# Two-layer kernel: the first attention residual of layer 0 is accumulated in PSUM and normalised from there

## The chip, the cores and the metric

The kernel runs on one core of one Trainium2 chip. The metric is device time in microseconds (us), the median of several runs. Inside the core, TensorE multiplies matrices into PSUM (eight banks of 128 partitions x 512 fp32), VectorE and ScalarE do elementwise work and read PSUM, GpSimd does small elementwise work and the indirect gathers, and SyncE issues the other transfers. Each engine takes its instructions in order and meets the others through semaphores.

## The reference, cut to what matters

Two transformer-like layers on 2 sequences of 512 tokens and 256 channels, all in fp32. Layer 0 is an RWKV attention and a mixture of 32 experts; layer 1 is another attention and another feed-forward block. Each block is wrapped alike. For layer 0's attention:

```
mod = silu(c) @ wmod                          # six rows of 256 per sequence: sa, ca, ga, sb, cb, gb
ga  = sign(ga) * max(|ga|, 0.25)              # the gate, floored in size
h   = layernorm(x) * (1 + ca) + sa
y   = sigmoid(r) * wkv(...)                   # from h
x   = x + ga * (y @ W_out.T)                  # the residual that the change touches
h2  = layernorm(x) * (1 + cb) + sb
x   = x + gb * moe(h2)                        # router, top 6 of 32 experts, shared expert
```

What matters here is the line with `ga` and the `layernorm` behind it: the gate is a vector over output channels, one for each sequence, and the new x has two readers: the LayerNorm of the expert block, and a DRAM buffer from which the last residual of layer 0 takes it up again.

## The kernel before, in words

Tokens lie in 8 tiles of 128, 4 (`TB`) to each sequence b; x is the SBUF tensor `X` of 128 x 8 x 256. The order of the work on each engine is written out by hand, one Python block for each engine, so that a step's place in its block is its place in that engine's queue.

Attention works on channels by time: units u = 0..3 are (sequence, half of the channels). VectorE runs `exponents(u)`, `sums(u)`, `outputs(u)`; `outputs(2b+1)` writes the last part of y for sequence b into `hT` and raises `yT_ready`. TensorE then projects: `project` (L518 to L524, matmul at L522) makes for each of 4 token tiles and each of 2 channel halves one 128x256 matmul with `wout` into two PSUM banks, (0, 1) for sequence 0 and (2, 3) for sequence 1. An fp32 matmul shows as two records. VectorE's `residual` (L1282 to L1294) multiplies the two banks by the gate row spread over the partitions (`modB0`, L1287, two instructions of 128x512) into SBUF and adds them to `X` (L1292, two more), raising `x_done`. `norm_stats` (L1260, one bn_stats for each tile) and `layer_norm` (L1262 to L1280) follow: aggregate, variance plus epsilon, GpSimd's power of -1/2 (`inverse_root`, L1143), then one tensor_scalar for each tile into `norm` (L1279). `layer_norm(2)` and `layer_norm(3)` are those behind this residual.

VectorE's order there (L1367 to L1396) is `sums(3)`, `residual` of sequence 0, its four bn_stats, `outputs(3)`, `layer_norm(2)`, `residual` of sequence 1, `layer_norm(3)` with its bn_stats, then for each sequence a scale and a shift of `norm` (L1394, L1396), which SyncE writes out as `h2_dram` for the gathers.

TensorE's order (L554 to L597): layer 1's modulation rows (L495), both projections, for each sequence eight transposes of `norm` into banks (0, 1) (L515) and the router's matmuls (L570), then the first half of the shared expert's first stage (L580), the ranking matmuls that need the routing mask (L601 to L606), and the second half of L580. ScalarE (`modulated`, L887) turns transposed tiles into `hT` with the modulation, and takes the sigmoid of the router's logits (L947). VectorE then selects the experts (L1404 to L1446), ranks the tokens and builds the gather lists up to `gidx` (L1521), which releases GpSimd's gathers (L1173) and with them the expert loop.

SyncE (L425 to L433) waits for `x_done` of a sequence and writes its `X` to `x1_dram`, waits for the sequence's h2 and writes it, in that order for both sequences, and when both writes of x have landed it loads the late expert weights (L433) over the memory in which `X` and `wout` lie. GpSimd's block before the gathers is: two inverse roots, `gate_rows` (L1148 to L1162, the gates' floor), two inverse roots. The gate rows go out to DRAM and come back spread over the partitions as `modB0` (L408, semaphore `modB_in[0]`).

## Time and profile before

| | us |
|---|---|
| median of 3 runs | 491.87 (491.0 to 492.24) |
| the profiled execution, its own time | 492.93 |
| its span, first to last instruction | 491.1 |
| mean granted TensorE clock | 0.921 of full speed |

The span is what the trace covers; the profiled execution's own time is 1.83 us longer, and the median of the runs is 1.06 us below it. The row of slices shows attention in the first fifth of the span, the expert loop from about 130 us to about 300 us, and layer 1 behind it.

### The profile page before, as it was taken

To read this page: it belongs to the slowest core of one execution; us is meant where nothing else is said; L and a number is where in the kernel's file an instruction comes from. 1 tells how busy PE (TensorE), PEld (TensorE's weight loads), DVE (VectorE), ACT (ScalarE), POOL (GpSimd) and SP (SyncE) were. 2 spreads that over 40 slices of the span, in tenths; PEclk is the share of its full clock that TensorE was granted. 3 is DMA by queue.
4 is the path that set the end of the run, shared out by engine and by line. 5 is a ranking of instruction groups with operands and counts; after the bars stand their busy time and mean duration, and the time that the engine had idled before them with its cause. 6 is when DMAs were issued, how large, how long until landed. Compare 5 with 4: busy or idle time off the path is not lost. (4 is left out here: it accounts for less than half of the span.)

```text
span 491.1 us, 5936 instructions
## 1 busy us (share of the span) xinstructions
PE 411.1 (84%) x1819; PEld 293.8 (60%) x1820; DVE 310.0 (63%) x726; ACT 191.6 (39%) x332; POOL 130.9 (27%) x143
## 2 busy tenths in 40 slices
PE   2888524598699999999998797389898999799995
PEld 0342123454477777777776536267676778688885
DVE  3489996879434444444443479868677956865432
ACT  2168670323222222222222144272696169422430
POOL 0160000000367777777777302000000000000000
PEclk9999775769799999999999989599999799899998
DMA  8309867395122333333337287700400000000101
GB/s 280 138 20 356 317 173 197 111 390 237 42 86 98 101 102 107 95 103 102 106 106 254 83 296 273 232 5 17 177 0 1 1 0 1 0 0 10 35 1 43
DMA packets 22878, 57.64 MB, mean 117 GB/s; under 512 B 3267, under 2 KB 14021, under 8 KB 21865
## 3 DMA queue, kind: packets, MB, share of 16 engines
q1 hardware_dynamic: 17432, 42.57, 25.4%
q0 software_dynamic: 5424, 14.82, 9.5%
q8 instruction: 10, 0.16, 0.2%
q14 instruction: 12, 0.09, 0.1%
HBM read 46.87 MB, written 10.51 MB: 117 GB/s over the span
## 5 line engine op out<-in xcount | busy, mean ns | idle before, releaser
L642 PE MATMUL bank<-arena,tile_mem 128*128 x224 | 76.8, 466 | 0.0
L1173 POOL DMA_INDIRECT tile_mem<-h_dram,gidx x57 | 55.4, 972 | 54.1 <-DVE gidx L1521 36.7
L1143 POOL TENSOR_TENSOR rstd<-ve,mhalf 128x4 f32<-128x4 f32 x8 | 8.1, 1015 | 212.6 <-DVE ve L1273 212.6
L1537 DVE TENSOR_TENSOR tile_mem<-tile_mem,bank 128x176 f32<-128x176 f32 x56 | 19.0, 338 | 68.7 <-ACT tile_mem L987 68.7
L1180 POOL DMA_INDIRECT y_dram<-norm,didx x56 | 55.3, 988 | 24.6 <-issue 13.4
L658 PE MATMUL bank<-arena,tile_mem 88*128 x224 | 57.7, 379 | 0.8 <-DVE tile_mem L1532 0.8
L658 PEld LDWEIGHTS bank<-arena,tile_mem 88*128 88x128 f32 x224 | 42.4, 190 | 15.8 <-issue 1.0
L738 PE MATMUL bank<-x_r,f_r 128*128 128x512 f32 x192 | 46.8, 404 | 4.3 <-DVE arena L1712 3.2
L642 PEld LDWEIGHTS bank<-arena,tile_mem 128*128 128x128 f32 x224 | 38.7, 193 | 12.1 <-issue 0.5
L738 PEld LDWEIGHTS bank<-x_r,f_r 128*128 128x128 f32 x192 | 36.6, 193 | 13.4 <-DVE arena L1712 3.7
L982 ACT ACTIVATE tile_mem<-bank 128x256 f32<-128x256 f32 x57 | 21.9, 384 | 51.4 <-PE bank L635 50.5
L738 PE MATMUL bank<-conv_r 128*128 128x512 f32 (+1 forms) x168 | 40.1, 395 | 1.3 <-ACT conv_r L1041 1.3
L987 ACT ACTIVATE tile_mem<-bank 128x176 f32<-128x176 f32 x56 | 17.8, 317 | 58.6 <-PE bank L642 58.6
L738 PEld LDWEIGHTS bank<-conv_r 128*128 128x128 f32 (+1 forms) x168 | 28.5, 170 | 11.8 <-issue 1.7
L1543 DVE COPY norm<-bank 128x256 f32<-128x256 f32 x56 | 23.8, 425 | 14.2 <-PE bank L658 13.6
L635 PE MATMUL bank<-con,tile_mem 128*128 128x128 f32 x114 | 23.0, 283 | 6.5 <-DMA tile_mem<-h_dram,gidx 6.2
L580 PE MATMUL bank<-hT,sh_mem 128*128 128x512 f32 (+1 forms) x48 | 27.1, 729 | 1.2 <-DVE norm L1543 1.2
L495 PE MATMUL bank<-arena,silc 128*2 128x512 f32 x24 | 15.2, 782 | 13.8 <-DMA arena<-wmod 8.7
L1532 DVE COPY tile_mem<-bank 88x256 f32<-88x256 f32 x56 | 23.6, 421 | 4.1 <-PE bank L650 3.6
L548 PE MATMUL bank<-hT,arena 128*128 128x512 f32 x48 | 21.9, 603 | 4.5 <-ACT arena L910 1.4
L635 PEld LDWEIGHTS bank<-con,tile_mem 128*128 128x128 f32 x114 | 15.9, 145 | 14.3 <-DMA tile_mem<-h_dram,gidx 7.6
L522 PE MATMUL bank<-arena,hT 128*128 128x256 f32 x32 | 11.1, 521 | 15.1 <-DVE hT L1365 15.1
(244 smaller groups left out, 708.9 us busy)
## 6 DMA issues: line engine op xcount, KB each, us to landing
arena<-w_gu SPq DMA_DIRECT2D x3, 2112.0 KB, 14.0
arena<-y_dram SPq DMA_DIRECT2D x8, 768.0 KB, 5.8
arena<-w_dn SPq DMA_DIRECT2D x4, 1408.0 KB
arena<-w_gu SPq DMA_DIRECT2D x2, 2464.0 KB, 16.4
arena<-w_f SPq DMA_DIRECT2D x6, 512.0 KB, 7.5
arena<-w_conv SPq DMA_DIRECT2D x5, 320.0 KB, 5.8
arena<-wmod SPq DMA_DIRECT2D x3, 512.0 KB, 8.4
arena<-wmod SPq DMA_DIRECT2D x2, 768.0 KB, 6.7
```

The lines of the kernel that those rows point to most:

```text
L548: mm = pe.matmul(bank[2 + 3 * c + i][:, :], rvk[:, k, m0:m0 + P], hT[:, k, b * S:(b + 1) * S], start=(k == 0), stop=(k == CT - 1))
L580: mm = pe.matmul(bank[2 + 2 * m + h][0:SH_ROWS[m], :], shgu[:, k, c0:c0 + SH_ROWS[m]], hT[:, k, b * S:(b + 1) * S], start=(k == 0), stop=( ...
L635: mm = pe.transpose(bank[r % 2][:, c * P:(c + 1) * P], xg[r][:, c * P:(c + 1) * P], ident)
L642: mm = pe.matmul(bank[2 + r % 2][:, 0:2 * M], xgT[r % 2][:, k * P:(k + 1) * P], gu[:, bass.ds(e[k], 2 * M)], start=(k == 0), stop=(k == CT ...
L658: mm = pe.matmul(bank[6 + r % 2][:, 0:C], hidT[r % 2][:, k * P:(k + 1) * P], dn[:, bass.ds(e[2 + k], C)], start=(k == 0), stop=(k == 1))
L738: mm = pe.matmul(dst, lhs, rhs, start=(i == 0 and k == 0), stop=(i == 2 and k == len(w[0]) - 1), skip_group_check=len(groups) > 1)
L982: act.activation(xgT[r % 2], bank[r % 2][:, 0:C], ACT.Copy).then_inc(xgT_ready, 1)
L1173: pool.indirect_dma_start(out=xg[j % 4], out_offset=None, in_=h2_dram, in_offset=bass.IndirectOffsetOnAxis(ap=gidx[:, j:j + 1].bitcast(U32 ...
L1180: pool.indirect_dma_start(out=y_dram, out_offset=bass.IndirectOffsetOnAxis(ap=didx[:, j:j + 1].bitcast(U32), axis=0), in_=yt[j % 4], in_of ...
L1532: dve.tensor_copy(hidT[r % 2], bank[4 + r % 2][0:MH, 0:2 * P]).then_inc(hidT_ready, 1)
L1537: tt(hid[r % 2], sil[r % 2], bank[2 + r % 2][:, M:2 * M], ALU.mult).then_inc(hid_ready, 1)
L1543: dve.tensor_copy(yt[r], bank[6 + r % 2][:, 0:C]).then_inc(y_ready, 1)
```

## The change

The sum of the residual moves into PSUM. TensorE first multiplies x by the identity into the banks (`preload_x`, four matmuls of 128x256 for each sequence, the first in each bank with the start flag), and then adds the projection onto it (`project`, no start flag). The gate is folded into the output weights: GpSimd makes for each sequence a copy of `wout` times the gate row (`gated_weights`, two products of 128 x 2 x 256 fp32, the second in place), behind `gate_rows` in its queue and behind a wait for `modB_in[0]`. `project` raises `half_done` after its second tile. `preload_x(1)` waits until unit 2 has left banks 2 and 3.

VectorE loses both `residual` calls of this layer. `sum_stats(b)` takes bn_stats from the banks, the first two tiles after `half_done`, the others after `proj_done`, and `layer_norm` 2 and 3 read the banks as well. ScalarE gets `keep_x(b)`: two copies of a bank each into `X`, which raise `x_done`; `keep_x(0)` stands before `modulated(2)`, `keep_x(1)` between `modulated(3)` and the sigmoid of the logits. The transposes of sequence 0 go to banks 5 and 7, those of sequence 1 to banks 0 and 1, and only the latter wait for `x_done`. The shared expert's first stage waits for both `x_done`. In layer 1 only the way in which a source is named changes.

```diff
--- before.py
+++ after.py
@@ -83,6 +83,8 @@
 
 SA, CA, GA, SB, CB, GB = range(6)
 MOD_BANKS = (2, 3, 4), (0, 1, 4)
+RES_BANKS = (0, 1), (2, 3)
+LN2_BANKS = (5, 7), (0, 1)
 
 
 RVK_ORDER = ([(c, i) for c in range(CT) for i in range(3)], [(c, i) for i in (0, 2, 1) for c in range(CT)])
@@ -235,7 +237,11 @@
         t1, t2, rz, mz = [[take(S) for _ in range(2)] for _ in range(4)]
         Bv = take(S)
         modg = take(3 * C)
-        sign0 = take(2 * C)[0:B, :].rearrange("p (h n) -> p h n", h=2)
+        wg_mem = take(2 * C)
+        sign0 = wg_mem[0:B, :].rearrange("p (h n) -> p h n", h=2)
+
+
+        wg = [wg_mem.rearrange("p (k n) -> p k n", k=CT), wout]
         wm0 = arena[:, DN0 - 6 * C * CT:DN0].rearrange("p (k n) -> p k n", k=CT)
 
 
@@ -326,6 +332,7 @@
         modg_ready = sem("modg_ready")
         yT_ready = sem("yT_ready")
         proj_done = sem("proj_done")
+        wg_ready, half_done = sem("wg_ready"), sem("half_done")
         x_done = sem("x_done")
         logit_done, score_ready = sem("logit_done"), sem("score_ready")
         mask_ready, rank_done = sem("mask_ready"), sem("rank_done")
@@ -515,12 +522,21 @@
                         mm = pe.transpose(bank[banks[c]][:, t * P:(t + 1) * P], norm[:, b * TB + t, c * P:(c + 1) * P], ident)
                     mm.then_inc(normT_done, 1)
 
-            def project(src, w, ks, b, rows, banks=(0, 1)):
+            def preload_x(b, banks):
 
                 for t in range(TB):
-                    for k in range(ks):
-                        mm = pe.matmul(bank[banks[t // 2]][:, (t % 2) * C:(t % 2 + 1) * C], src(k, t), w[0:rows[k], k, :],
-                                       start=(k == 0), stop=(k == ks - 1))
+                    pe.matmul(bank[banks[t // 2]][:, (t % 2) * C:(t % 2 + 1) * C], ident, X[:, b * TB + t, :],
+                              start=(t % 2 == 0), stop=False, skip_group_check=True)
+
+            def project(b, banks):
+
+                for t in range(TB):
+                    for k in range(CT):
+                        mm = pe.matmul(bank[banks[t // 2]][:, (t % 2) * C:(t % 2 + 1) * C],
+                                       hT[:, k, b * S + t * P:b * S + (t + 1) * P], wg[b][:, k, :],
+                                       start=False, stop=(k == CT - 1), skip_group_check=True)
+                    if t == 1:
+                        mm.then_inc(half_done, 1)
                 mm.then_inc(proj_done, 1)
 
             pe.wait_ge(par_in, 32)
@@ -548,21 +564,22 @@
                         mm = pe.matmul(bank[2 + 3 * c + i][:, :], rvk[:, k, m0:m0 + P],
                                        hT[:, k, b * S:(b + 1) * S], start=(k == 0), stop=(k == CT - 1))
                     mm.then_inc(rvk_done, 1)
-            pe.wait_ge(wout_in, 16)
-
-
             pe.wait_ge(hT_ready, CT * B)
             mod_rows(1, range(3))
             for b in range(B):
                 if b:
                     mod_cols((SA, CA, SB, CB), modrow1, 6, 4)
+                    pe.wait_ge(exparg_ready, 3 * CT * b + 3)
+                    pe.wait_ge(v_used, CT * b + 1)
                 else:
                     pe.wait_ge(modrow_ready, 5)
+                preload_x(b, RES_BANKS[b])
+                pe.wait_ge(wg_ready, b + 1)
                 pe.wait_ge(yT_ready, CT * (b + 1))
-                project(lambda k, t: hT[:, k, b * S + t * P:b * S + (t + 1) * P], wout, CT, b, [P] * CT, ((0, 1), (2, 3))[b])
+                project(b, RES_BANKS[b])
             pe.wait_ge(route_in, 32)
             for b in range(B):
-                transposes(B + b, b, (x_done, b + 1))
+                transposes(B + b, b, (x_done, b) if b else None, LN2_BANKS[b])
 
                 pe.wait_ge(hT_ready, CT * (B + b + 1))
                 for t in range(b * TB, (b + 1) * TB):
@@ -592,7 +609,7 @@
                     mm.then_inc(shy_done, 1)
 
             pe.wait_ge(sh_in, 32)
-            pe.wait_ge(yT_ready, CT * B)
+            pe.wait_ge(x_done, B)
             pe.wait_ge(modcol_ready, 3)
             shared_in(0, range(3))
 
@@ -884,7 +901,7 @@
                 for c in range(CT):
                     act.wait_ge(normT_done, CT * n + c + 1)
                     dst = hT[:, c, b * S:(b + 1) * S]
-                    act.activation(dst, bank[c][:, :], ACT.Identity, bias=modcol[:, layer, CT * sh + c, b:b + 1],
+                    act.activation(dst, bank[banks[c]][:, :], ACT.Identity, bias=modcol[:, layer, CT * sh + c, b:b + 1],
                                    scale=modcol[:, layer, CT * sc + c, b:b + 1]).then_inc(hT_ready, 1)
 
             def exps(u):
@@ -941,8 +958,19 @@
                 act.activation(dst[:, w * sh:w * (sh + 1)], bank[4][:, w * sh:w * (sh + 1)], ACT.Copy)
                 ins = act.activation(dst[:, w * sc:w * (sc + 1)], bank[4][:, w * sc:w * (sc + 1)], ACT.Identity, bias=1.0)
             ins.then_inc(modcol_ready, 1)
-            modulated(2, 0, 0, SB, CB)
-            modulated(3, 1, 0, SB, CB)
+
+            def keep_x(b):
+
+                act.wait_ge(norm_ready, B + b + 1)
+                for h in range(2):
+                    t0 = b * TB + 2 * h
+                    ins = act.activation(X[:, t0:t0 + 2, :].rearrange("p t c -> p (t c)"), bank[RES_BANKS[b][h]][:, :], ACT.Copy)
+                ins.then_inc(x_done, 1)
+
+            keep_x(0)
+            modulated(2, 0, 0, SB, CB, LN2_BANKS[0])
+            modulated(3, 1, 0, SB, CB, LN2_BANKS[1])
+            keep_x(1)
             act.wait_ge(logit_done, 1)
             act.activation(scores[:, :, :].rearrange("p t e -> p (t e)"), bank[6][:, 0:NT * E], ACT.Sigmoid)\
                .then_inc(score_ready, 1)
@@ -1161,8 +1189,20 @@
                 settle()
                 pool.tensor_tensor(g, g, sign0, ALU.mult).then_inc(modg_ready, 1)
 
+            def gated_weights():
+
+                pool.wait_ge(wout_in, 16)
+                pool.wait_ge(modg_ready, 2)
+                pool.wait_ge(modB_in[0], 16 * 4 * B)
+                for b in range(B):
+                    if b:
+                        pool.wait_ge(wg_ready, b)
+                    pool.tensor_tensor(wg[b], wout, modB0[:, b, 0:C].unsqueeze(1).to_broadcast([P, CT, C]), ALU.mult)\
+                        .then_inc(wg_ready, 1)
+
             pool.wait_ge(modrow_ready, 3)
             gate_rows()
+            gated_weights()
             for n in range(B, 2 * B):
                 inverse_root(n)
 
@@ -1257,7 +1297,27 @@
 
             def norm_stats(t, src):
 
-                step(dve.bn_stats(out=stats[:, t, :], in_=src[:, t, :]))
+                step(dve.bn_stats(out=stats[:, t, :], in_=src(t)))
+
+            def x0(t):
+
+                return X[:, t, :]
+
+            def x_sum(t):
+
+                b, i = divmod(t, TB)
+                return bank[RES_BANKS[b][i // 2]][:, (i % 2) * C:(i % 2 + 1) * C]
+
+            def x2(t):
+
+                return X2[:, t, :]
+
+            def sum_stats(b):
+
+                for t in range(TB):
+                    if t % 2 == 0:
+                        dve.wait_ge((half_done, proj_done)[t // 2], b + 1)
+                    norm_stats(b * TB + t, x_sum)
 
             def layer_norm(n, src, stats_done=False):
 
@@ -1276,7 +1336,7 @@
                     dve.wait_ge(normT_done, CT * (n - B + 1))
                 dve.wait_ge(rstd_ready, n + 1)
                 for t in tiles:
-                    ins = ts_(norm[:, t, :], src[:, t, :], mv[:, t, 0:1], rstd[:, t:t + 1], ALU.subtract, ALU.mult)
+                    ins = ts_(norm[:, t, :], src(t), mv[:, t, 0:1], rstd[:, t:t + 1], ALU.subtract, ALU.mult)
                 ins.then_inc(norm_ready, 1)
 
             def residual(x, b, gate, done, free, tmp, banks=(0, 1)):
...
@@ -1375,18 +1435,13 @@
             exponents(3)
             outputs(2)
             sums(3)
-            tmp0 = [t1[0], t2[0]]
-            dve.wait_ge(yT_ready, CT * B - 1)
+            sum_stats(0)
+            outputs(3)
+            layer_norm(2, x_sum, stats_done=True)
+            sum_stats(1)
+            layer_norm(3, x_sum, stats_done=True)
+
             dve.wait_ge(modB_in[0], 16 * 4 * B)
-            residual(X, 0, modB0[:, 0, 0:C], 1, 1, tmp0)
-            for t in range(TB):
-                norm_stats(t, X)
-            outputs(3)
-            layer_norm(2, X, stats_done=True)
-            dve.wait_ge(yT_ready, CT * B)
-            residual(X, 1, modB0[:, 1, 0:C], 2, 2, tmp0, (2, 3))
-            layer_norm(3, X)
-
             for b in range(B):
                 dve.wait_ge(normT_done, CT * (B + b + 1))
                 v = norm[:, b * TB:(b + 1) * TB, :]
...
```

## Rows read from the trace of the kernel before

**Rows 1.** Timeline (start, length, engine, line, operation), residual of sequence 0.

```profile
59.63 4.66 PE L522 MATMUL bank<-arena,hT 128*128 128x256 f32 x16
73.20 1.28 DVE L1287 TENSOR_TENSOR arena<-bank,tile_mem 128x512 f32<-128x512 f32 x2
74.52 1.29 DVE L1292 TENSOR_TENSOR arena<-arena 128x512 f32<-128x512 f32 x2
79.96 6.41 PE L522 MATMUL bank<-arena,hT 128*128 128x256 f32 x16 [15.09 <-DVE hT L1365]
```

**Rows 2.** Timeline from the second projection's end to the routing scores.

```profile
86.21 1.04 PE L515 MATMUL bank<-con,norm 128*128 128x128 f32 x8
86.48 1.29 DVE L1287 TENSOR_TENSOR arena<-bank,tile_mem 128x512 f32<-128x512 f32 x2 [3.48 <-PE bank L522]
88.41 1.97 PE L570 MATMUL bank<-router,hT 128*128 128x32 f32 x16 [1.16 <-ACT hT L887]
89.13 1.40 DVE L1260 BATCH_NORM_STATS2 stats<-arena 128x6 f32<-128x256 f32 x4
92.35 1.38 DVE L1279 TENSOR_SCALAR norm<-arena,mv,rstd 128x256 f32<-128x256 f32 x4 [1.20 <-POOL rstd L1143]
93.65 1.22 DVE L1394 TENSOR_TENSOR norm<-norm,tile_mem 128x1024 f32<-128x1024 f32 x1
93.79 1.97 PE L515 MATMUL bank<-con,norm 128*128 128x128 f32 x8 [3.41 <-DVE norm L1279]
96.59 1.28 ACT L947 ACT_TABLE_LOAD   x1
96.62 3.62 PE L570 MATMUL bank<-router,hT 128*128 128x32 f32 x16 [0.87 <-ACT hT L887]
100.70 0.43 DVE L1404 TENSOR_TENSOR tile_mem<-scores,cbias 128x256 f32<-128x256 f32 x1 [1.93 <-ACT scores L947]
```

**Rows 3.** Timeline of the routing stage, up to the first gather.

```profile
100.06 8.31 PE L580 MATMUL bank<-hT,sh_mem 128*128 128x512 f32 x12
108.61 0.29 DVE L1446 CAST mask<-mask 128x256 bf16<-128x256 f32 x1
109.68 5.40 PE L580 MATMUL bank<-hT,sh_mem 128*128 128x512 f32 x12
115.58 0.68 DVE L1454 TENSOR_TENSOR tile_mem<-tile_mem,bank 96x512 f32<-96x512 f32 x1
128.94 1.22 POOL L1173 DMA_INDIRECT tile_mem<-h_dram,gidx  x1 [36.69 <-DVE gidx L1521]
```

**Rows 4.** Two lines' instructions: duration ns min/median/max, first and last start.

```profile
L1162 POOL TENSOR_TENSOR arena<-arena x1: 1642/1642/1642, 31.4 to 31.4; 2x512 f32<-2x512 f32 x1
L1326 DVE TENSOR_TENSOR arena<-arena x4: 691/692/694, 27.9 to 62.1; 128x512 f32<-128x512 f32 x4
```

**Rows 5.** Timeline: SyncE's last issue of a spread gate row.

```profile
37.57 0.43 SPq L408 DMA_DIRECT2D gb<-modg_dram  x1
```

**Rows 6.** DMA issues: KB each, median us from issue to landing.

```profile
gb<-modg_dram SPq DMA_DIRECT2D x2, 128.0 KB, 3.6
```

**Rows 7.** As rows 4: scalings from PSUM and from SBUF.

```profile
L1674 DVE TENSOR_SCALAR hT<-bank,modcol x2: 802/803/804, 404.9 to 405.7; 128x512 f32<-128x512 f32 x2
L1254 DVE TENSOR_SCALAR tile_mem<-tile_mem x2: 419/419/419, 360.4 to 444.4; 128x512 f32<-128x512 f32 x2
L1279 DVE TENSOR_SCALAR norm<-arena,mv,rstd x32: 402/410/687, 8.6 to 443.0; 128x256 f32<-128x256 f32 x32
```

**Rows 8.** As rows 4: ScalarE's copy of a PSUM bank into SBUF.

```profile
L967 ACT ACTIVATE norm<-bank x4: 577/590/597, 125.8 to 301.3; 128x512 f32<-128x512 f32 x4
```

**Rows 9.** Windows: stretch, us, PE busy, ...; granted TensorE clock third from the end.

```profile
92.50:93.00 0.50, 0.00 (x0) 0.00 (x0) 0.50 (x2) 0.00 (x0) 0.00 (x0) 0.50 0.05 16
99.50:105.50 6.00, 6.00 (x11) 2.90 (x11) 4.49 (x36) 1.97 (x3) 0.00 (x0) 0.50 1.00 362
```

**Rows 10.** Timeline: SyncE's issue of the late expert weights.

```profile
100.49 1.30 SPq L433 DMA_DIRECT2D arena<-w_gu  x3
```

More of the change, by code:

```diff
@@ L1304, in _ @@
                 if b == 0:
-                    layer_norm(0, X)
+                    layer_norm(0, x0)
                     row_copies(range(1))
@@ L1309, in _ @@
                     row_copies(range(1, 3))
-                    layer_norm(1, X)
+                    layer_norm(1, x0)
                     mod_cols(0, ((SB, CB),), 1)
@@ L1720, in _ @@
             combine(0, 1)
-            norm_stats(0, X2)
-            norm_stats(1, X2)
+            norm_stats(0, x2)
+            norm_stats(1, x2)
             combine(2)
-            norm_stats(2, X2)
+            norm_stats(2, x2)
             combine(3)
-            norm_stats(3, X2)
-            layer_norm(4, X2, stats_done=True)
+            norm_stats(3, x2)
+            layer_norm(4, x2, stats_done=True)
             weight_low(convl, convw, convh, (conv_high, 1), conv_low)
@@ L1730, in _ @@
             combine(4)
-            norm_stats(4, X2)
+            norm_stats(4, x2)
             hidden_low(0)
@@ L1734, in _ @@
             combine(5)
-            norm_stats(5, X2)
+            norm_stats(5, x2)
             combine(6, 7)
-            norm_stats(6, X2)
-            norm_stats(7, X2)
-            layer_norm(5, X2, stats_done=True)
+            norm_stats(6, x2)
+            norm_stats(7, x2)
+            layer_norm(5, x2, stats_done=True)
             dve.tensor_copy(hsl[64:65, 2, :], par[64:65, P_ZERO:P_ZERO + 1].to_broadcast([1, S]))
@@ L1755, in _ @@
             residual(X2, 0, ga1[:, 0, :], 3, 3, tmp1)
-            layer_norm(6, X2)
+            layer_norm(6, x2)
             conv_low_part(1)
@@ L1771, in _ @@
             ffn_hidden(0, other_sequence)
-            layer_norm(7, X2)
+            layer_norm(7, x2)
             gate_floor1(gb1, 32 * B)
```

## The prediction

> **What bounds the kernel now.** I read the chain that ended last first; it covers only the end of layer 1, so it says nothing of this stage. Then the row of slices, to find the stage (the fifth to the tenth slice), then the timeline from 45 us to 130 us, which is the view that decides, and the lines' durations for the prices. The reader is to see three things. VectorE is the bound up to the last piece of y: its instructions stand back to back, and the two residual instructions of sequence 0 [rows 1] lie between `sums(3)` and `outputs(3)`, so that the second projection, which waits for `outputs(3)` alone (15.09 us idle), waits for them too. From the second projection on, everything is one chain: projection to 86.4, residual 86.48 to 89.13, bn_stats, GpSimd's root, `norm` done at 93.73, transposes, router, scores, L1404 at 100.70 [rows 2]. Behind it VectorE alone carries selection and ranking up to the gather at 128.94, with TensorE close behind it [rows 3]. The expert loop cannot start before that gather and nothing in it depends on the absolute time. So a microsecond taken from this chain is a microsecond of the whole, as long as nothing else becomes late.
>
> **The change part by part.**
>
> *TensorE's added work* is 8 matmuls of 128x256. Eight such calls took 4.66 us where the clock rose on the way and 6.41 us mostly at half speed [rows 1], so four cost 2.3 to 3.2 us. Sequence 0: they start where the first projection started, 59.63, and push its end from 64.3 to at most 67.5; VectorE asks for those banks at 73.2. Sequence 1: they follow at once and end by 71; the second projection starts after 77. Cost nothing, with 2 us or more of cover. Queued behind them is only the second projection.
>
> *GpSimd's two products* of 128x512 (two inputs). The widest product in the trace is 2x512 and took 1.64 us [rows 4]; I take the same for 128 partitions, 3.3 us for both. They start when the spread gate rows have landed: last issue at 37.57 [rows 5], 3.6 us to landing [rows 6], so 41 us. Ready at 43 and 45, asked for at about 62 and 77. The cover is 17 us for the first; if each took ten times as long, 16 us, they would end at 57 and 73, still in time. Behind them in GpSimd's queue is only the root for `layer_norm(2)`, at about 78.
>
> What they may cost is VectorE's speed beside them. L1326 reads two SBUF tensors; its four instances, the second of them under GpSimd's product at 31.4, took 691 to 694 ns [rows 4]: no loss. L1279 ran beside GpSimd's gate rows at 23.6 and its longest instance is 687 ns against 410 [rows 7]: a loss of 0.28 us. Bounds: nothing, or about five VectorE instructions under 3.3 us losing 0.28 us each, 1.4 us. Between 41 and 45 VectorE runs products of two tensors and scans, so I take nothing.
> The Trainium skill (SBUF, "Who interferes with whom") says that a VectorE instruction with two SBUF inputs contends with a GpSimd instruction that reads SBUF. The trace does not bear it out on VectorE's side for L1326; by the rule the sum would be up to 1.4 us worse.
>
> *The residual of sequence 0* leaves VectorE: 73.20 to 75.81, 2.61 us [rows 1]. Its four bn_stats stay in place and read banks that have been ready for 5 us or more. By the timeline the inverse that `outputs(3)` needs is ready just when the bn_stats end, so nothing is late there: `outputs(3)` and the second projection come 2.61 us sooner, 77.35 to 83.8.
>
> *The residual of sequence 1*: 86.48 to 89.13, 2.65 us [rows 2], is on the chain and goes. Of the four bn_stats (1.40 us [rows 2]) two run after `half_done` while TensorE makes the second half: 0.70 us more. `layer_norm(2)` ends at about 80.9 and the first half is done at about 80.8, so VectorE is free for them.
>
> *LayerNorm from PSUM.* L1674, a tensor_scalar with two pointer scalars from PSUM, took 803 ns for 512 elements; L1279, the same from SBUF, 410 ns for 256; L1254, in SBUF, 419 ns for 512 [rows 7]. What 256 elements less are worth I take from the two ways in which the trace handles 512: 0.69 us (L1326 [rows 4]) and 0.42 us (L1254), 0.27 us apart. L1674 less 0.27 leaves 0.53 us for 256 from PSUM, about 0.12 us more than 0.41. Four on the chain in `layer_norm(3)`: 0.5 us lost; bounds 0 and 1.0 us. bn_stats from PSUM is not in the trace; bounds 0 and the same 0.13 us each, two on the chain; I take 0.
> The Trainium skill (VectorE: DVE Perf Modes, "Why PSUM operands drop a tier") says that an fp32 operand in PSUM holds VectorE to one element a cycle, where a tensor_scalar in SBUF gets two. The durations agree with it. By a sum in which the source made no difference the change would gain 0.5 us more.
>
> Together: 2.61 + 2.65 + 0.70 - 0.50 = 5.46 us sooner; `norm` of sequence 1 is done at 88.3 in place of 93.73.
>
> *ScalarE's copies*, 0.59 us each [rows 8], 1.1 to 1.2 us for two. `keep_x(0)` runs at 81 to 82, and `modulated(2)` behind it has its first transposes at 84.5: free. `keep_x(1)` stands between `modulated(3)` and the table load and sigmoid of the scores; the router's matmuls run beside it. If the router takes 3.62 us [rows 2], the copies (1.1) and the table load (1.28) fit into it: free. If it is quicker, ScalarE ends last; that is in the next step.
>
> *TensorE's clock in the transposes and the router.* The eight transposes and the sixteen router records of sequence 0 took 1.04 and 1.97 us, those of sequence 1 1.97 and 3.62 us [rows 2]: between them TensorE stood idle for 3.4 us and the clock fell to half speed [rows 9]. Now the router of sequence 0 ends at about 88.0 and the transposes of sequence 1 start at 88.3: no gap. I take them at full speed. From the start of those transposes to L1404 it was 6.91 us. Now: 2.20 us to the router's start (88.41 less 86.21) and 1.97 us of router make 4.2 us; ScalarE: its `hT` writes end at about 2.15, copies to 3.3, table load to 4.6, sigmoid and L1404 at 5.0; VectorE's h2 work, four instructions of 1.22 us from 93.65 before [rows 2], ends at 5.0 as well. Gain 1.9 us, not 2.7, since `keep_x(1)` is now last. L1404 comes at 93.4, 7.3 us sooner.
>
> *What is given back.* The first half of the shared expert took 8.31 us, mostly at half speed (0.50 from 99.5 to 105.5 [rows 9]), and ended at 108.37, 0.5 us before the mask at 108.90; so the ranking and the second half (5.40 us) found a clock at full speed [rows 3]. Now it starts at 92.5 with the clock up, ends at about 97.7, and the mask comes at 93.4 + 8.2 = 101.6. TensorE stands idle for 3.9 us, longer than the 3.3 us after which it was at half speed before. Then the ranking costs 0.5 us more, and the second half, 5.1 us of work at full speed, takes about 7.3 us: 4.1 us at half speed, until the clock rises 5.5 us after TensorE took up work again (in the second projection it rose 5.5 us after the start, so that only the last of its 6.41 us was at full speed), and 3.1 us at full. VectorE wants its last part 6.7 us after the mask (115.58 less 108.90) and has it at about 8.7: 2.0 us lost. Bounds: 0 (clock stays) and 5.0 us (half speed to the end: 0.5 + 10.3 us from the mask's ranking on).
>
> *SyncE.* `x_done` of sequence 0 moves from 75.8 to 82, behind it the h2 write, which now waits for 90.8: free. `x_done` of sequence 1 comes at about 91.6, and the late weights are issued at about 95.5 in place of 100.49 [rows 10], 5 us sooner; at 14 us to landing they are there long before the first gather.
>
> **Sum**: 5.46 + 1.9 - 2.0 = 5.4 us. Against the profiled execution, 492.93 us: 487.5 us; the median is 1.06 us below it, 491.87 us: 486.5 us.
>
> **The rivals.**
> (a) *The clock stays up through the wait for the mask* (or the idle time there is shorter): nothing is given back, 7.3 us, 484.6 us. For it: the clock also stayed up over gaps of 1.2 us; against it: the gap is 3.9 us.
> (b) *The clock is down for the router of sequence 1 after all.* Then that chain keeps its 6.91 us, the first half of the shared expert is slow as before, ends just before the mask, and the second half finds full speed: 5.46 us, 486.4 us. Same time by another way.
> (c) *TensorE stays at half speed through the second half*: 5.46 + 1.9 - 5.0 = 2.4 us, 489.5 us.
> (d) *Slower: GpSimd's products hold VectorE.* If GpSimd's time went by partitions, each product might take 13 us (eight times the row), and if VectorE's instructions beside it all ran as L1279's worst (687 in place of 410), it would lose 10.5 of 26 us, on the chain before `outputs(3)`: 5.4 gained, 10.5 lost, 497.0 us. It turns the sign from about 6.7 us for each product. Against it: L1326 kept its 0.69 us beside GpSimd, and 2x512 already took 1.64 us, which looks like time by elements in a partition.
> (e) *The chain is not what it seems*, a transfer or wait behind the scores holds the first gather where it is: no change, 491.9 us. Against it: every instruction from 100.70 to 128.94 hangs on the one before, and the late weights have over 10 us.
>
> **Chances.** Forecast, with (b), which gives the same time: 0.58; (a) 0.20; (c) 0.13; (d) 0.03; (e) 0.06. The time is 486.5 us. The range takes in (a) with 1 us for scatter and for LayerNorm and bn_stats at their better bound, and (c) with little beyond it: 483.6 to 489.8 us. 0.3% of 491.87 us is 1.5 us, about what a measurement can tell from no change; (a), (b), (c) and the forecast all lie beyond it: faster 0.91, same 0.06, slower 0.03.
>
> **What would show it.** In the changed profile: no L1287 and L1292 between 70 and 90 us; the second projection starting at 77.3, not 79.96; two bn_stats before its end; the scaling in `layer_norm` at 0.53 us each; `norm` of sequence 1 at 88.3; its transposes at 1.04 us and its router at 1.97 us; the sigmoid of the scores right behind a table load that follows two copies; the first half of the shared expert in about 5.2 us, an idle TensorE of 4 us and a slow clock behind it; VectorE idle 2 us ahead of its last shared product; the first gather at about 123.5. GpSimd's products longer than 7 us, or VectorE's instructions at 41 to 45 us longer than 0.69 us, would make me wrong, and so would a late-weight load that ends after the gathers.

## The result

The changed kernel takes 489.39 us (median of 20 runs, 485.96 to 494.23), the kernel before 491.96 us (median of 20, of which one took 616.1 us). The ratio, which leaves out the slow runs of both, is 0.9951 with a 95% interval of 0.9928 to 0.9974, so the change saves 2.4 us, between 1.3 and 3.5 us. Forecast were 5.4 us. The sign, the place and the range were right; the size was less than half.

Both profiled executions begin the stage at the same moment (the scan of `exponents(0)` at 26.65 and 26.63 us), so their times can be laid side by side. First VectorE and GpSimd in the changed kernel at 41 to 47 us, the instructions of `sums(1)` (start, length, engine, line, operation):

```profile
41.51 1.20 DVE L1401 TENSOR_TENSOR_SCAN arena<-arena 128x512 f32<-128x512 f32 x1
42.52 2.93 POOL L1200 TENSOR_TENSOR arena<-arena,tile_mem 128x512 f32<-128x512 f32 x2 [9.51 <-DMA gb<-modg_dram]
42.81 1.53 DVE L1404 TENSOR_TENSOR arena<-arena 128x512 f32<-128x512 f32 x1
44.26 1.75 DVE L1405 TENSOR_TENSOR arena<-arena 128x512 f32<-128x512 f32 x1
46.04 0.69 DVE L1407 TENSOR_TENSOR arena<-arena 128x512 f32<-128x512 f32 x1
```

The reader is to see 1.53 and 1.75 us for two products of 128x512 that take 0.69 us in the kernel before, while GpSimd's two products run (42.52 to 45.45). The instruction after them is back at 0.69 us. That is 1.9 us of VectorE's chain, and it was forecast at nothing.

The rest of the stage, same view of the changed kernel:

```profile
75.09 1.42 DVE L1300 BATCH_NORM_STATS2 stats<-bank 128x6 f32<-128x256 f32 x4
79.38 6.63 PE L535 MATMUL bank<-arena,hT 128*128 128x256 f32 x16 [9.91 <-DVE hT L1425]
86.05 0.76 DVE L1300 BATCH_NORM_STATS2 stats<-bank 128x6 f32<-128x256 f32 x2 [2.12 <-PE bank L535]
88.62 1.90 DVE L1339 TENSOR_SCALAR norm<-bank,mv,rstd 128x256 f32<-128x256 f32 x4 [1.19 <-POOL rstd L1171]
90.58 1.09 PE L522 MATMUL bank<-con,norm 128*128 128x128 f32 x8 [0.56 <-DVE norm L1339]
92.77 3.62 PE L587 MATMUL bank<-router,hT 128*128 128x32 f32 x16 [1.10 <-ACT hT L904]
96.85 0.43 DVE L1459 TENSOR_TENSOR tile_mem<-scores,cbias 128x256 f32<-128x256 f32 x1 [1.29 <-ACT scores L975]
```

Against [rows 1, 2]: the residual instructions are gone, the four bn_stats of sequence 0 follow `sums(3)`, the second projection starts at 79.38 in place of 79.96, two bn_stats stand behind its end in place of two residual pairs and four bn_stats, and `norm` of sequence 1 ends at 90.52 in place of 93.73. Its transposes are at full speed (1.09 us against 1.97), the second router is not (3.62 us as before). L1459, the first line of the selection, starts at 96.85, 3.85 us sooner than its counterpart (100.70).

Then the routing stage of the changed kernel, which answers to [rows 3]:

```profile
96.21 6.77 PE L597 MATMUL bank<-hT,sh_mem 128*128 128x512 f32 x12
104.75 0.29 DVE L1501 CAST mask<-mask 128x256 bf16<-128x256 f32 x1
105.10 0.28 PE L618 MATMUL bank<-mask,tri 128*128 128x256 bf16 x1 [2.12 <-DVE mask L1501]
105.82 7.08 PE L597 MATMUL bank<-hT,sh_mem 128*128 128x512 f32 x12
109.61 0.69 DVE L1509 TENSOR_TENSOR tile_mem<-tile_mem,bank 128x512 f32<-128x512 f32 x1 [1.67 <-PE bank L597]
113.41 0.68 DVE L1509 TENSOR_TENSOR tile_mem<-tile_mem,bank 96x512 f32<-96x512 f32 x1
126.76 1.22 POOL L1213 DMA_INDIRECT tile_mem<-h_dram,gidx  x1 [38.25 <-DVE gidx L1576]
```

The mask is 3.86 us sooner, the first gather 2.18 us (126.76 against 128.94). In between, the shared expert's second half takes 7.08 us in place of 5.40, and VectorE waits 1.67 us for TensorE at L1509. The granted clock (third from the end of each line) says why:

```profile
92.50:98.00 5.50, 5.23 (x18) 4.25 (x19) 3.96 (x10) 2.86 (x5) 0.00 (x0) 0.50 0.77 274
99.00:105.00 6.00, 3.98 (x10) 1.47 (x8) 5.73 (x55) 1.88 (x2) 0.00 (x0) 1.00 0.96 359
106.00:109.00 3.00, 3.00 (x4) 1.26 (x5) 1.78 (x9) 0.33 (x1) 0.00 (x0) 0.50 1.01 434
109.50:115.00 5.50, 4.34 (x13) 1.85 (x12) 5.18 (x19) 1.60 (x3) 0.00 (x0) 1.00 1.02 436
```

TensorE finished the first half at 102.98 and stood idle until the mask at 105.10. By stretches of 0.1 us the clock rose at 99.0, was still up when TensorE took up work again, fell at 105.8 and rose again at 109.2. In the kernel before the first half ended 0.6 us ahead of the ranking and the clock stayed up.

What the two scalings cost, the same view as [rows 7], of the changed kernel:

```profile
L1339 DVE TENSOR_SCALAR norm<-bank,mv,rstd x8: 534/535/544, 80.9 to 90.0; 128x256 f32<-128x256 f32 x8
L1300 DVE BATCH_NORM_STATS2 stats<-bank x8: 414/416/433, 75.1 to 86.4; 128x6 f32<-128x256 f32 x8
```

From PSUM 0.535 us against 0.41 from SBUF, as estimated (0.53); bn_stats from PSUM costs nothing (0.416 against 0.41).

A table by stage follows, worked out from the timelines of all kernels. Its marks are starts and ends on VectorE: the scan of `exponents(0)`, the scan of `exponents(2)`, the end of the last y, the end of `norm` of sequence 1, the start of the selection, the end of the mask, the end of the gather list.

```
us                        before  after  doubled timed  four   both   fill   fill2  before  before
                                         (e9)    (e4)   (e3)   (e5)   (e8)   (e10)  +prod   +fill
                                                                                    (e2)    (e11)
exponents(0) to (2)        22.09  24.01  25.53   22.10  23.97  22.09  22.09  22.10  24.11   22.09
to the last y              31.16  28.59  28.60   28.72  28.34  28.51  28.53  28.73  31.14   31.16
to norm of sequence 1      13.83  11.29  10.57   10.63   9.88  11.02  11.11  10.62  12.84   14.02
to the selection            6.97   6.33   6.32    6.33   6.89   6.33   4.95   4.95   6.97    4.96
to the mask                 8.20   8.19   8.20    8.19   8.20   8.18   8.19   8.19   8.20    8.18
to the gather list         19.73  21.42  19.73   19.73  21.51  20.68  22.00  19.78  19.74   19.73
sum                       101.98  99.83  98.95   95.70  98.79  96.81  96.87  94.37 103.00  100.14
```

The sum fell by 2.15 us from before to after, and the measured gain is 2.4 us: the stage is enough to account for the effect. Behind it the profiled executions differ. From the first gather to the last scatter the twelve profiles take 151.7 to 155.2 us, the kernel before 151.8, the changed kernel's two profiles (the second is e6) 153.2 and 155.2. Two executions of one kernel thus lie 2.0 us apart there; whether the change has any part in it is not shown. It is one reason why the profiled spans (491.2 and 491.1 us) show no gain where the medians do.

### The profile page after: what moved, and what is told of

Its sections match the earlier page's. It is cut to its first block and busy times, and to the rows that moved or that the text cites. A ratio compares the mean times of both kernels' runs of the same rounds, so it can differ in the third digit from the quotient of the medians.

```text
span 491.2 us, 5968 instructions
## 1 busy us (share of the span) xinstructions
PE 415.0 (84%) x1835; PEld 296.1 (60%) x1836; DVE 308.1 (63%) x718; ACT 193.7 (39%) x336; POOL 134.1 (27%) x145
## 5 line engine op out<-in xcount | busy, mean ns | idle before, releaser
L755 PE MATMUL bank<-x_r,f_r 128*128 128x512 f32 x192 | 48.0, 411 | 4.3 <-DVE arena L1767 3.3
L564 PE MATMUL bank<-hT,arena 128*128 128x512 f32 x48 | 23.3, 635 | 6.4 <-DVE arena L1408 2.7
L597 PE MATMUL bank<-hT,sh_mem 128*128 128x512 f32 (+1 forms) x48 | 25.8, 700 | 1.2 <-DVE norm L1598 1.2
L667 PE MATMUL bank<-con,tile_mem 128*88 128x128 f32 x112 | 21.6, 275 | 0.8 <-issue 0.5
```

The source lines that it names most:

```text
L564: mm = pe.matmul(bank[2 + 3 * c + i][:, :], rvk[:, k, m0:m0 + P], hT[:, k, b * S:(b + 1) * S], start=(k == 0), stop=(k == CT - 1))
L597: mm = pe.matmul(bank[2 + 2 * m + h][0:SH_ROWS[m], :], shgu[:, k, c0:c0 + SH_ROWS[m]], hT[:, k, b * S:(b + 1) * S], start=(k == 0), stop=( ...
L667: mm = pe.transpose(bank[4 + r % 2][0:MH, k * P:(k + 1) * P], hid[r % 2][:, k * MH:(k + 1) * MH], ident)
L755: mm = pe.matmul(dst, lhs, rhs, start=(i == 0 and k == 0), stop=(i == 2 and k == len(w[0]) - 1), skip_group_check=len(groups) > 1)
```

## The experiments

Theory H: a GpSimd product that reads SBUF and a VectorE instruction with two SBUF inputs exclude each other, and the 1.9 us come from there. Theory C: the rest of the missing gain is TensorE's clock, once in the second router and once behind the wait for the mask. The rival to H is a loss from another cause (moved memory, the transfers); the rival to C is TensorE's queue.

**e2, the products alone, in the kernel before.**

```diff
@@ kernel before, GpSimd, behind gate_rows() @@
+            pool.wait_ge(modB_in[0], 16 * 4 * B)
+            for b in range(B):
+                pool.tensor_tensor(wg0, wout, <gate row b>, ALU.mult).then_inc(modg_ready, 1)
+                pool.wait_ge(modg_ready, 3 + b)
```

> The kernel before, with GpSimd's two products of 128x512 added at the place they have in the changed kernel (their result is read by nobody). Theory H (GpSimd's product and a VectorE instruction with two SBUF inputs exclude each other): VectorE's two products at L1344 and L1345 take about 1.5 and 1.75 us in place of 0.69, the first gather moves from 128.9 to about 130.8 us, and the whole is 1.9 us slower (0.4%). Rival N (the long VectorE instructions in the changed kernel have another cause, such as the moved memory or the transfers): those instructions stay at 0.69 us and the time does not move.

Timeline of this kernel:

```profile
40.48 0.69 DVE L1353 TENSOR_TENSOR arena<-arena 128x512 f32<-128x512 f32 x1
40.75 3.21 POOL L1172 TENSOR_TENSOR arena<-arena,tile_mem 128x512 f32<-128x512 f32 x2 [10.07 <-DMA gb<-modg_dram]
41.09 1.75 DVE L1354 TENSOR_TENSOR arena<-arena 128x512 f32<-128x512 f32 x1
42.87 1.63 DVE L1356 TENSOR_TENSOR arena<-arena 128x512 f32<-128x512 f32 x1
44.43 0.68 DVE L1357 TENSOR_TENSOR arena<-arena,bank 128x512 f32<-128x512 f32 x1
```

The product at 40.48 had begun before GpSimd's and kept its 0.69 us; the next two waited. The stage from `exponents(0)` to `exponents(2)` is 24.11 us against 22.09: 2.0 us lost by the products alone. Which two instructions are hit differs from the changed kernel, the sum does not. The whole did not move (ratio 1.0001, 0.9968 to 1.0033): in this execution the clock rose earlier in the second projection (5.43 us against 6.41), and 1 us of net loss lies inside the interval. A loss of 1.9 us of the whole, as forecast, does not, so that part of the forecast failed. The stage speaks for H; the time alone would not have.

**e9, twice the products.** The changed kernel with the first product made three times.

```diff
+                for i in range(2):
+                    pool.tensor_tensor(wg[0], wout, <gate row 0>, ALU.mult).then_inc(modg_ready, 1)
+                    pool.wait_ge(modg_ready, 3 + i)
                 for b in range(B):
```

> The changed kernel, with GpSimd's first product made three times, so that four products of 128x512 stand where two stood. Theory H (while a GpSimd product runs, a VectorE instruction with two SBUF inputs waits for it): the two more products hold VectorE for up to 1.9 us more, mostly at the two-SBUF products of sums(1) and of outputs(0); from the start of exponents(0) to that of exponents(2) it takes 25.5 to 26 us, against 24.0 in the changed kernel and 22.1 before, and the time rises by 1.5 to 2 us. Rival F (VectorE loses a fixed 1.9 us at this place, whatever GpSimd's work): 24.0 us and no more time.

```profile
42.94 0.69 DVE L1408 TENSOR_TENSOR arena<-arena 128x512 f32<-128x512 f32 x1
42.99 3.42 POOL L1198 TENSOR_TENSOR arena<-arena,tile_mem 128x512 f32<-128x512 f32 x2 [9.86 <-DMA gb<-modg_dram]
43.54 1.75 DVE L1409 TENSOR_TENSOR arena<-arena 128x512 f32<-128x512 f32 x1
45.33 1.63 DVE L1411 TENSOR_TENSOR arena<-arena 128x512 f32<-128x512 f32 x1
46.50 3.27 POOL L1204 TENSOR_TENSOR arena<-arena,tile_mem 128x512 f32<-128x512 f32 x2
46.89 0.68 DVE L1412 TENSOR_TENSOR arena<-arena,bank 128x512 f32<-128x512 f32 x1
47.60 1.05 DVE L1414 TENSOR_TENSOR arena<-arena 128x512 f32<-128x512 f32 x1
48.57 1.75 DVE L1422 TENSOR_TENSOR arena<-arena 128x512 f32<-128x512 f32 x1
```

The stage takes 25.53 us, 3.4 us more than without products and 1.5 us more than with two. The third product is partly free: it runs beside L1412 (46.89, 0.68 us), which reads one input from PSUM. The loss goes with GpSimd's work and spares the instruction with a single SBUF input, so it is no fixed loss: the rival F falls. The time (0.9951, 0.9919 to 0.9984) did not rise by 1.5 us as forecast. In the profiled execution the last stage took 19.73 us where the changed kernel's took 21.42, which makes up for the loss; whether it did so in the other executions is not shown.

**e4 and e7, the products moved.** In `gated_weights` GpSimd waits until the products fall beside instructions most of which read PSUM. Run twice (e7 is the same kernel).

```diff
                     if b:
                         pool.wait_ge(wg_ready, b)
+                        pool.wait_ge(exparg_ready, 7)   # for the second product
+                    else:
+                        pool.wait_ge(yT_ready, 1)       # for the first product
```

> The changed kernel, with GpSimd's products moved: the first waits for the first piece of y (outputs(0) done), the second also for the first exponent argument of unit 2, so that they run beside VectorE's scan and the instructions of exponents(2), of which only one reads two SBUF tensors. Theory H: the 1.9 us lost at 42 to 46 us is gone, at most 0.5 us is lost at 51 to 54 us; the second projection starts at about 77.9 in place of 79.4, and the first gather comes 1.4 to 1.9 us sooner, unless the stage behind gives it back by a clock that falls. Rival N: the loss stays or moves along undiminished.

> The kernel with the timed products once more, for its time and for how steady its stages are. Theory: from exponents(0) to exponents(2) 22.1 us again, and from the last y to norm of sequence 1 between 9.9 and 11.4 us; from the mask to the gather list 19.7 us where the clock stays up, up to 21.5 us where it falls. The time is 0.985 to 0.992 of before.

Timeline of e4:

```profile
46.62 1.22 DVE L1386 TENSOR_TENSOR_SCAN arena<-wneg,bank 128x512 f32<-128x512 f32 x1
46.87 1.26 POOL L1203 TENSOR_TENSOR arena<-arena,tile_mem 128x512 f32<-128x512 f32 x1 [15.97 <-DVE hT L1428]
47.87 0.81 DVE L1389 TENSOR_TENSOR arena<-arena 128x512 f32<-128x512 f32 x1
48.60 0.68 DVE L1390 TENSOR_TENSOR arena<-bank,arena 128x512 f32<-128x512 f32 x1
48.83 1.26 POOL L1203 TENSOR_TENSOR arena<-arena,tile_mem 128x512 f32<-128x512 f32 x1 [0.69 <-DVE arena L1389]
49.20 0.73 DVE L1391 SCALAR_TENSOR_TENSOR arena<-bank,par,arena 128x512 f32<-128x512 f32 x1
49.86 0.78 DVE L1421 TENSOR_TENSOR arena<-arena 128x512 f32<-128x512 f32 x1
```

The same two products take 1.26 us each, and VectorE loses 0.12 us at 47.87 and 0.1 us at 49.86, the two instructions with two SBUF inputs; the scan and the products with a PSUM input beside GpSimd are at their usual length. The first stage is back at 22.10 us and the whole at 0.9883 (0.9841 to 0.9926), the second time 0.9879 (0.9852 to 0.9905): about 6 us faster than before. Against the changed kernel that is 3.5 us by its first ratio (0.9951) and 2.3 us by that of e6 (0.9926), which was measured beside e7. H stands. By the stages e4 is 4.1 us shorter than the changed kernel; 1.9 of these are H's, 0.7 lie around the second projection (5.97 us against 6.63), and 1.7 in the last stage, which took 19.73 us in both executions. There the clock stayed up from 97.2 us to the gather list. Nothing was edited at that place, and e9, whose products were not moved, took 19.73 us as well: that gain comes with the clock (theory C), not with the placing of the products.

**e3 and e5, one more part of the shared expert ahead of the ranking**, in the changed kernel and with the timed products.

```diff
-            shared_in(0, range(3))
+            shared_in(0, range(4))
...
-            shared_in(0, range(3, 2 * SHT))
+            shared_in(0, range(4, 2 * SHT))
```

> The changed kernel, with four in place of three of the shared expert's six first-stage parts ahead of the ranking matmuls, so that TensorE is busy until just before the mask. Theory C (the second half is late because the clock falls while TensorE waits for the mask): the clock stays up, VectorE's 1.67 us wait ahead of its second shared product goes, and the first gather comes 1.5 to 2 us sooner than in the changed kernel (126.8 in its profile). Rival M (VectorE waits because TensorE simply has that part queued behind the ranking, whatever the clock): the same wait goes too, but the clock is down behind the mask as before and the last product then waits in its place; gain under 0.5 us. Rival R: the fourth part delays the ranking by more than it saves, no gain.

> Both edits of the two kernels before together. If H and C hold and add up, the first gather comes at about 123.3 us, 3.3 us sooner than in the changed kernel and 5.5 us sooner than in the kernel before, and the median is about 486.2 us, or 0.989 of before. If one eats the other (with the stage earlier, TensorE waits longer for the mask even with four parts), about 1.5 us less than that.

TensorE in e3:

```profile
95.00 9.18 PE L597 MATMUL bank<-hT,sh_mem 128*128 128x512 f32 x16
104.02 0.27 PE L618 MATMUL bank<-mask,tri 128*128 128x256 bf16 x1
104.73 3.65 PE L597 MATMUL bank<-hT,sh_mem 128*96 128x512 f32 x8
111.32 1.56 PE L605 MATMUL bank<-sh_mem,tile_mem 128*128 128x256 f32 x6 [2.86 <-DVE tile_mem L1509]
115.04 2.91 PE L605 MATMUL bank<-sh_mem,tile_mem 128*128 128x256 f32 x6
```

The clock did stay up through the mask, and VectorE's wait of 1.67 us is gone. But TensorE now runs out of work behind the second half, at 108.45, and stands idle to 111.32; the clock falls at 112.9, and the last matmuls ahead of the gather list run on a slow TensorE (2.91 us for six records of L605, which took 1.54 in the changed kernel). The stage is 21.51 us, as slow as without the edit. In e5 the four parts took 10.05 us and ended behind the mask: the ranking began 1.35 us after VectorE's last instruction of the mask, in e4 0.35 us after it; the stage took 20.68 us, 0.95 more than in e4. So in e3 the idle time only moved, in e5 rival R came true. The forecast for e3 was wrong in its mechanism (its first gather came 1.0 us sooner, counted from `exponents(0)`, but by a second projection of 5.22 us). That for e5 was near in the numbers (0.989 of before, and a first gather 3.3 us sooner than in the changed kernel, where 3.0 was measured), but with the timed products alone it was 4.1 us, so the edit made e4 slower there instead of adding its part. In time e3 is 0.9914 (0.9878 to 0.9949) and e5 0.9905 (0.987 to 0.9941), neither to be told from the kernel it was made of.

**e8, e10 and e11, the idle time filled.** Matmuls whose result nobody reads (fillers) keep TensorE at work: e8 (on e4) around the router; e10 also ahead of the ranking; e11 puts both into the kernel before (three fillers behind the first router, since its idle time is longer).

```diff
+            pe.wait_ge(sh_in, 32)             # waits that else stand behind the router
+            pe.wait_ge(modcol_ready, 3)
+            def fill(n, to=4):
+                pe.matmul(bank[to][:, 0:n], ident, shgu[:, 0, 0:n], start=True, stop=True)
             for b in range(B):
                 transposes(...)
+                fill(512)
...                                       # behind the router's matmuls of sequence 0
+                fill(256)
...                                       # e10 and e11 only
             shared_in(0, range(3))
+            for _ in range(4):
+                fill(512, 1)
```

> The kernel with the timed products, and with three matmuls added whose result nobody reads, in TensorE's idle time around the router: 512 columns behind the transposes of either sequence, 256 behind the router's matmuls of sequence 0. Theory C1 (the clock falls ahead of the second router because TensorE has too little to do there): the clock stays up, the second router takes 1.97 us in place of 3.62, and from the end of norm of sequence 1 to L1404's line it takes about 5.2 us in place of 6.3; the first half of the shared expert takes about 5.4 us in place of 8.1, and then TensorE waits longer for the mask, so the clock may fall there and give the 1.1 us back. Rival C2: the clock falls all the same, since the router's own narrow matmuls do not hold it, and the time stays as it was.

> The kernel with timed products and fillers around the router, and with four more matmuls of 512 columns whose result nobody reads, between the first half of the shared expert and the ranking, where TensorE was idle for 3.75 us before the mask. Theory C: the clock stays up through the wait, the second half takes 5.4 us in place of 7.45, and from the mask to the gather list it takes 19.7 us in place of 22.0; from exponents(0) to the gather list 94.6 us in place of 96.9, and the whole is 1 us faster than with the timed products alone (95.7 us there). Rival Q: the stage is 22 us for another reason (TensorE's queue behind the ranking), and nothing is gained.

> The kernel before, with the same fillers (behind the transposes, three of 512 columns behind the router of sequence 0, four ahead of the ranking). It asks how much of the last kernel is owed to the clock alone, without the change. Theory C: the second router takes 1.97 us, the first half of the shared expert 5.4, the scores come 1.6 us sooner and the mask with them, nothing is given back: 1.5 to 2 us faster than before. Rival G: the clock gains nothing here, since VectorE's h2 work takes 5.1 us behind norm of sequence 1 anyway and the fillers in the queue hold the transposes up; no change.

TensorE in e8, then in e10:

```profile
88.69 1.97 PE L595 MATMUL bank<-router,hT 128*128 128x32 f32 x16 [0.24 <-ACT hT L914]
90.50 5.40 PE L607 MATMUL bank<-hT,sh_mem 128*128 128x512 f32 x12
99.64 0.39 PE L628 MATMUL bank<-mask,tri 128*128 128x256 bf16 x1 [3.75 <-DVE mask L1514]
100.84 7.45 PE L607 MATMUL bank<-hT,sh_mem 128*128 128x512 f32 x12
```

```profile
90.60 1.97 PE L595 MATMUL bank<-router,hT 128*128 128x32 f32 x16 [0.24 <-ACT hT L916]
92.41 5.40 PE L607 MATMUL bank<-hT,sh_mem 128*128 128x512 f32 x12
97.64 3.60 PE L586 MATMUL bank<-sh_mem,con 128*128 128x512 f32 x8
101.56 0.28 PE L630 MATMUL bank<-mask,tri 128*128 128x256 bf16 x1 [0.32 <-DVE mask L1516]
102.28 5.40 PE L607 MATMUL bank<-hT,sh_mem 128*128 128x512 f32 x12
```

In e8 the second router takes 1.97 us and the selection comes 1.38 us sooner (4.95 against 6.33). Then TensorE waits 3.75 us for the mask, the second half takes 7.45 us, and the last stage 22.00 us: all is given back, and more. In e10 that wait is filled and the second half is at 5.40 us again, the stage at 19.78. The four fillers are the only edit between the two, so for this stage C is shown by one profile of each, and its rivals fall. The clock of all runs agrees: the mean granted clock is 0.943 to 0.950 in e10's six runs, 0.937 to 0.943 in e8's. From `exponents(0)` to the gather list it is 94.37 us, 7.6 us less than before and 5.5 less than in the changed kernel. The whole does not follow: e8 0.9868 (0.9836 to 0.9899), e10 0.9874 (0.9837 to 0.9912), e7 0.9879. e8's stage is 1.1 us longer than e7's and 2.5 us longer than e10's, and neither shows in the times. The forecast that e10 would gain 1 us on the whole was not borne out, and I claim no gain for the fillers beyond the stage in this kernel. In the profiles a part is lost behind the stage: from the first gather to the last scatter e8 took 151.7 us, e10 153.5; why is open.

In e11 the fillers bring the kernel before 1.84 us in the stage (6.97 to 4.96 us to the selection, nothing given back), ratio 0.9947 (0.9912 to 0.9982): as much as the whole change brought, with none of it. That the two gains add up is shown by the stages in part (1.3 us from e4 to e10) and not by the times.

**e6, the changed kernel again.**

> The changed kernel once more. Theory: 24.0 us from exponents(0) to exponents(2) in every profile, since it follows from the order of the queues; the 21.4 us from the mask to the gather list is a matter of when the clock falls and may come out anywhere from 19.7 to 21.5. The time is 0.993 to 0.997 of before. If the stage from the mask is 21.4 us again, the loss there belongs to the change; if it is 19.7, it belonged to the one profiled execution.

Ratio 0.9926 (0.9898 to 0.9955). Its stages are 24.11, 28.46, 11.23, 6.32, 8.20 and 21.39 us, all six within 0.15 us of the first profile. VectorE's first product started at 42.91, ahead of GpSimd's at 43.03, and kept its 0.69 us; the next two took 1.75 and 1.63, as in e2. So neither the 1.9 us nor the 1.7 us were the accident of one execution. But both profiled executions were among the longest of this kernel (493.42 and 493.19 us, medians 489.11 and 489.39), and those of e4 and e7 were the shortest of theirs. That the last stage takes 21.4 us in a typical execution of the changed kernel is therefore not shown.

## Why the prediction was wrong

By its own steps, forecast and measured, in us against before:

| step | forecast | measured |
|---|---|---|
| residual of sequence 0 off VectorE | -2.61 | -2.57 |
| GpSimd's products beside VectorE | 0 (bound +1.4) | +1.92 |
| residual and half of bn_stats of sequence 1, less PSUM's price | -2.85 | -2.54 |
| clock in transposes and router | -1.9 | -0.64 |
| given back behind the mask | +2.0 | +1.69 |
| sum | -5.4 | -2.14 |

*The step that failed* is the second: "I take nothing". 1.9 of the 3.2 missing microseconds are there. The reading behind it was wrong in a way worth seeing. L1326 kept its 0.69 us beside GpSimd [rows 4], but by the timeline it had started at 27.89 and 31.20 and GpSimd's products (L1158, L1162) at 28.05 and 31.38: VectorE was first both times. e2 shows the same pair of cases in one place: the instruction that started at 40.48, ahead of GpSimd, took 0.69 us, the next two 1.75 and 1.63. So the row did not test the case that the change made. The Trainium skill (SBUF, "Who interferes with whom") says both halves, that two SBUF inputs contend with a GpSimd instruction that reads SBUF, and that the order of issue decides who blocks; the prediction cited the first and set it aside on a row that the second explains. The traces agree with both, with 0.69 us where VectorE was first and up to 1.75 us where it was not. The bound of 1.4 us was too small as well: it took the loss per instruction from L1279's worst (0.28 us), where a blocked instruction waits for the rest of a GpSimd product, up to 1.1 us here. The cover given for the products' length (17 us) was right and beside the point: the price is not when they end but what runs beside them. Rival (d) named this mechanism, but with a price by partitions (13 us each) that the trace refutes: 1.26 us each in e4.

*The clock in the router* is the second miss, 1.3 us. The transposes were at full speed as forecast (1.09 us). The router was not: the clock fell at about 92.2, inside a gap of 1.10 us and behind one of 0.56 us, although TensorE was recorded as busy for 2.91 of the 4 us before. The forecast took the absence of a long gap as enough; in each of the nine profiles without fillers the second router took 3.6 us, in the three with them 1.97.

*The rest held.* Both residuals, the overlap of two bn_stats, LayerNorm's 0.5 us from PSUM, GpSimd's and TensorE's added work finding room, `keep_x(0)` and the late weights costing nothing, and the wait behind the mask: the forecast 2.0 us were 1.7, though by a gap of 2.1 us, not 3.9, since the first half ran partly slow, and with a clock that rose 4.1 us after TensorE had taken up work again, not 5.5. The 0.3 us in the third line lie in the second projection, which took 6.63 us against 6.41 and started 0.1 us later behind the last y; from its end to `norm` of sequence 1 it is 4.51 us against 7.36, the 2.85 us of the forecast.

Rival (c) (2.4 us saved, 489.5 us) came closest in time, but not by its mechanism: TensorE was not at half speed to the end of the second half. (a) did not happen here and (b) only in part; the last stage of e4, e7 and e9 (19.73 us each) is what (b) described: a slow router and a slow first half (8.1 us against 6.77), which ended 0.7 to 0.8 us before the ranking and left the clock up. So the 1.7 us hang on when the clock rises in the first half, and that differs between executions of nearly the same kernel.

What stays open: why the clock fell and rose where it did. In the runs with fillers in the gaps of 0.56 to 1.2 us around the router it stayed up there, and with the 3.75 us ahead of the ranking filled it stayed up there too; how much of either would have done is not shown. Nor was it tried to fold the gates in on another engine; with the timed products some 0.2 us is left there.

## What to carry to other kernels

Work moved to an idle GpSimd is not free when it reads SBUF beside a busy VectorE: list what VectorE runs in that stretch, count the instructions with two SBUF inputs, and place the GpSimd work with semaphores beside those that read PSUM. Here two waits were worth 1.9 us of the stage, and the kernel with them is about 6 us faster than before, where the change alone was 2.4 (by the stages 1.7 us of the difference are the clock's). When a row of the trace is to clear an overlap of suspicion, look who started first. And where TensorE is not the bound, a gain ahead of it can lengthen its idle time and come partly back as a slow clock in the next stretch in which TensorE is needed, as 1.7 us did here; look at what it does between the place of the gain and that stretch, and try what filling it brings.

## What the runs showed of the hardware

- GpSimd's fp32 product of 128x512 with two SBUF inputs took 1.26 us beside VectorE instructions of which most read PSUM (e4) and 1.27 to 1.76 us beside those with two SBUF inputs (after, e2, e9); a product of 2x512 had taken 1.64 us, so its time does not go by partitions.
- A VectorE product of 128x512 with two SBUF inputs (0.69 us) took up to 1.75 us when GpSimd's had begun first and ran on beside it, 0.81 us when GpSimd's was near its end (e4); with one input in PSUM it stayed at 0.68 us.
- A bn_stats of 128x256 costs the same from PSUM (0.416 us) as from SBUF (0.41), a tensor_scalar with two pointer scalars 0.535 against 0.41 us.
- In the changed kernel TensorE was recorded as busy for 2.1 of the 3 us from 89 to 92, with matmuls of 32 columns and transposes, and the clock fell to half speed all the same at about 92.2; whether their form has a part in it was not tested.
